# A recommendation tower on eight cores: the MLP's dense part and biases made at other places, second layer with the batch on partitions

**Profile.** One profiled execution on the slowest core, in us unless ns is written; L12 is line 12 of the kernel. 1 busy time (PEld: TensorE's weight loads), 2 busy tenths in 40 slices (PEclk: granted clock), 3 DMA queues, 4 the chain that ended last, 5 costly groups with the idle time before them and its releaser, 6 DMA issues.

```text
span 105.3 us, 1630 instructions; the slowest of 8 cores (102.2 to 105.3 us)
## 1 busy us (share of the span) xinstructions
PE 98.3 (93%) x459; PEld 75.5 (72%) x459; DVE 66.4 (63%) x213; ACT 59.2 (56%) x196; POOL 72.8 (69%) x71
## 2 busy tenths in 40 slices
PE   5999999999997719999999999999999999999991
PEld 4788796547664217667688887888888888888990
DVE  1004176474999239849898568988748897778111
ACT  3100114437697923279835697894588788886110
POOL 0277405778999998969989668785846889896000
PEclk9999999999999999999999999999999999999999
DMA  0883599911256512383111799400000000000000
GB/s 7 173 213 51 119 227 237 369 45 12 20 22 183 172 23 19 37 219 126 12 22 52 203 217 179 131 8 0 3 6 0 0 3 0 0 0 0 0 6 0
DMA packets 10460, 8.21 MB, mean 78 GB/s; under 512 B 4193, under 2 KB 8986, under 8 KB 10451
## 3 DMA queue, kind: packets, MB, share of 16 engines
q1 hardware_dynamic: 8909, 7.08, 27.9%
q0 software_dynamic: 672, 0.17, 3.3%
q10 hardware_dynamic: 870, 0.86, 3.2%
HBM read 7.91 MB, written 0.20 MB: 77 GB/s over the span
## 4 chain that ended last, share of the span: by engine, by line
PE 61%; DMA 24%; POOL 6%; issue 3%; SPq 2%; ACT 1%; DVE 1%; DVEq 0%
PE x_ps L411 9%; DMA far<-x_scratch 8%; PE ya L442 7%; PE ya L443 7%; PE ya L447 7%; PE yv L442 6%; PE yv L443 6%; PE yv L447 6%; POOL rows L330 6%; DMA rows<-table,ids_sb 6%; DMA w<-w_t 4%; PE x_bank L452 4%; DMA ids_in_sb<-ids_base 3%; DMA x_scratch<-rows 2%; PE yv L494 2%
## 5 line engine op out<-in xcount | busy, mean ns | idle before, releaser
L595 ACT ACTIVATE prod<-ya,x 128x128 f32<-128x128 f32 x160 | 45.9, 376 | 19.0 <-PE ya L447 9.6
L691 DVE SCALAR_TENSOR_TENSOR vacc<-yv,x,vacc 128x128 f32<-128x128 f32 x136 | 38.7, 344 | 9.4 <-PE yv L447 7.0
L351 POOL TENSOR_TENSOR pacc<-pacc,prod 128x512 f32<-128x512 f32 x23 | 29.6, 1288 | 6.5 <-ACT prod L595 4.7
L330 POOL DMA_INDIRECT rows<-table,ids_sb x21 | 24.2, 1153 | 9.5 <-ACT x_held L580 5.0
L411 PE MATMUL x_ps<-far,w1s 120*128 120x256 f32 (+1 forms) x70 | 15.8, 340 | 2.9 <-DVE far L660 2.9
L411 PEld LDWEIGHTS x_ps<-far,w1s 120*128 120x128 f32 x70 | 11.4, 190 | 7.6 <-DVE far L660 4.0
L442 PE MATMUL ya<-w_hi,x_hi 128*128 128x512 f32 x32 | 14.3, 447 | 0.0
L442 PE MATMUL yv<-w_hi,x_hi 128*128 128x512 f32 (+1 forms) x32 | 13.9, 433 | 0.0
L443 PE MATMUL ya<-w_lo,x_hi 128*128 128x512 f32 x32 | 12.6, 392 | 0.0
L447 PE MATMUL ya<-w_hi,x_lo 128*128 128x512 f32 x32 | 12.5, 391 | 0.0
L443 PE MATMUL yv<-w_lo,x_hi 128*128 128x512 f32 (+1 forms) x32 | 12.2, 382 | 0.0
(11 more groups left out here) (76 smaller groups left out, 101.0 us busy)
## 6 DMA issues: line engine op xcount, KB each, us to landing
far<-x_scratch SPq DMA_DIRECT2D x9, 280.0 KB
w<-w_t SPq DMA_DIRECT2D x9, 256.0 KB, 6.1
wt<-w_top SPq DMA_DIRECT2D x2, 512.0 KB
w<-w_both ACTq DMA_DIRECT2D x1, 480.0 KB, 6.2
w<-w_both ACTq DMA_DIRECT2D x1, 360.0 KB, 8.5
near<-x_scratch SPq DMA_DIRECT2D x3, 120.0 KB
rows<-table,ids_sb POOLq DMA_INDIRECT x21, 3.7
w<-w_t SPq DMA_DIRECT2D x1, 192.0 KB, 7.1
```

The source lines that it names most:

```text
L330: nc.gpsimd.indirect_dma_start(out=rows[u][0:n, j * D:(j + 1) * D], out_offset=None, in_=table, in_offset=bass.IndirectOffsetOnAxis(ap=ids ...
L351: nc.gpsimd.tensor_tensor(out, out, pr[:, j + 1, :], ALU.add).then_inc(added, 1)
L595: last = nc.scalar.activation(prod[:, tile % PROD_BUFS, k, j * S:(j + 1) * S], bank[:, j * S:(j + 1) * S], ACT.Copy, scale=x0_scalar(tile, ...
L691: nc.vector.scalar_tensor_tensor(out=half, in0=bank[:, j * S:(j + 1) * S], scalar=x0_scalar(tile, GM * g + j), in1=half, op0=ALU.mult, op1 ...
```

**Timings so far.**

| | us |
|---|---|
| time, median of 3 runs (lowest, highest) | 107.54 (106.77, 108.28) |
| profiled execution, its time | 107.09 |
| profiled execution, span of its slowest core | 105.3 |
| spans of the eight cores | 102.2 to 105.3 |
| busy: PE, DVE, ACT, POOL | 98.3, 66.4, 59.2, 72.8 |

**Task.**

```python
# e: 39 embedding rows of 16 per sample, gathered from 39 tables -> x0 [B, 39, 16]
def _cin_layer(x0, xk, W, b):
    out = jnp.einsum('bhd,bmd,shm->bsd', xk, x0, W) + b[None, :, None]
    return jax.nn.relu(out)
x1 = _cin_layer(x0, x0, W1, b1)          # 128 maps
x2 = _cin_layer(x0, x1, W2, b2)          # 128 maps
p1 = x1.sum(axis=-1); p2 = x2.sum(axis=-1)
z = jnp.concatenate([p1, p2], axis=-1)   # [B, 256]
h = jnp.concatenate([z, dense_ctx], axis=1)      # + 16 dense columns
h = jnp.maximum(h @ W_top1 + b_top1, 0.0)        # 272 -> 512
h = jnp.maximum(h @ W_top2 + b_top2, 0.0)        # 512 -> 256
y = h @ W_top3                                   # 256 -> 1
```

**Patch.** Four things are done together. The dense part of the MLP's first layer (`mlp_dense`) is computed within tile 1, right ahead of unit 2's layer 1, into the unused half of the bank `x1_ps`; ScalarE copies it to SBUF in tile 2 and, in the last tile, writes it into the PSUM regions on which the p1 and p2 matmuls then add (`seed_h1`). The second bias, broadcast to 64 partitions by its load, is written to PSUM by ScalarE (`seed_h2`) in place of a matmul. The second layer has the batch on partitions: four matmuls of 256 columns in place of eight of 64, after which one VectorE instruction does ReLU, multiplication by the third weights and the sum along the row, and one transpose puts the result on one partition. The p1 part is split in two halves, before and after the last sum. In tile 2 the sum of tile 1 comes at group 8 in place of 6, and unit 3's layer 1 begins at group 7 in place of 6; one gather of unit 4 comes two GpSimd additions later. The loads of the dense part are queued behind those of the layer-2 weights.

```diff
--- before.py
+++ after.py
@@ -87,7 +87,8 @@
     NEAR_AT = [None, 2, 0, 0]
     X0_AT = [4, 5, 4, 4]
     PAIRS_AT = [[4] * KT, [3, 3, 3, 3, 5, 5, 5], [1, 2, 4, 5, 7, 8, 9], [1, 2, 4, 5, 7, 8, 9]]
-    L1_AT = [[5, 5, 5, 6, 6, 6, 6], [5, 5, 6, 6, 7, 7, 8]] + [[6, 7, 8, 10, 11, 12, 13]] * 2
+    L1_AT = [[5, 5, 5, 6, 6, 6, 6], [5, 5, 6, 6, 7, 7, 8], [7, 8, 9, 10, 11, 12, 13],
+             [6, 7, 8, 10, 11, 12, 13]]
     RELU_AT = [7, 8, 14, 14]
     LO_AT = [8, 8, 15, 15]
     P1_AT = 1
@@ -100,16 +101,23 @@
     HELD = [UNIT_START[u] < max(SPLIT_FROM) for u in range(UNITS)]
     HELD_TILES = sum(n for n, held in zip(UNIT_TILES, HELD) if held)
 
-    LATE_GATHERS = [(2, 1, 1, 1, 0, 0)] * 2
-
-    FOLD_AT, X2_AT, P2_AT = 6, 7, 9
-    assert TB * D == P and all(at <= FOLD_AT for at in T_AT)
+    LATE_GATHERS = [(2, 1, 1, 1, 0, 0), (2, 1, 1, 0, 0, 1)]
+
+    FOLD_AT = [None] + [8 if tile == 2 else 6 for tile in range(1, TILES)]
+    X2_AT = [None] + [at + 1 for at in FOLD_AT[1:]]
+    P2_AT = 9
+
+    DENSE_UNIT, HOLD_AT = 2, (2, 4)
+
+    SEED_AT = (3, 5)
+    assert (a_before[LAST] + 2) % A_RING == A_RING - 2 and (v_before[LAST] + 3) % V_RING == 0
+    assert TB * D == P and all(at <= min(FOLD_AT[1:]) for at in T_AT)
 
     WARM_COLS = 256
     WARM_UPS = (15, 2, 2)
 
     HID1, HID2 = w_top1.shape[1], w_top2.shape[1]
-    C1, C2 = HID1 // P, HID2 // P
+    C1 = HID1 // P
     DENSE = dense_t.shape[0]
 
     CHUNK = 2 * GM * S
@@ -166,10 +174,12 @@
         wt1 = sb("wt1", [P, 2, HID1])
         wt1_dense = sb("wt1_dense", [DENSE, HID1])
         wt2 = sb("wt2", [P, C1, HID2])
-        wt3 = sb("wt3", [P, C2])
-        bt2 = sb("bt2", [1, HID2])
+        wt3 = sb("wt3", [BATCH, HID2])
+        bt2 = sb("bt2", [BATCH, HID2])
+        h1_dense = sb("h1_dense", [P, C1 * BATCH])
         hid1 = sb("hid1", [P, C1, BATCH])
-        hid2 = sb("hid2", [P, C2, BATCH])
+        hid2 = sb("hid2", [BATCH, HID2])
+        y_col = sb("y_col", [BATCH, 1])
         y_sb = sb("y_sb", [1, BATCH])
 
         yv = [pb(f"yv{i}", [P, GM * S]) for i in range(V_RING)]
@@ -188,11 +198,14 @@
         assert all(len(x) == KT for x in far_bank_of)
         far_banks_before = [0, len(FAR_BANKS[0])]
 
+
+
         HALF = C1 // 2
-        h1_v_ps, h1_a_ps = x1_ps[:, 0:HALF * BATCH], near_ps[:, 0:HALF * BATCH]
+        h1_v_ps, h1_a_ps = x1_ps[:, 0:HALF * BATCH], ya[A_RING - 2][:, 0:HALF * BATCH]
+        dense_ps = x1_ps[:, C1 * BATCH:2 * C1 * BATCH]
         h1_ps = [(h1_v_ps, h1_a_ps)[c // HALF][:, c % HALF * BATCH:(c % HALF + 1) * BATCH] for c in range(C1)]
         idle_ps = ya[A_RING - 1][:, 0:WARM_COLS]
-        h2_ps = yv[0][:, 0:C2 * BATCH]
+        h2_ps = yv[0][0:BATCH, 0:HID2]
         y_ps = x2_bank[0:1, 256:256 + BATCH]
 
         ids_in = sem("ids_in")
@@ -200,6 +213,11 @@
         w1_in = [sem(f"w1_in{i}") for i in range(len(W1_PARTS))]
         w2_in = [sem(f"w2_in{c}") for c in range(len(w2_chunks))]
         mlp_in = sem("mlp_in")
+        dense_in = sem("dense_in")
+        dense_full = sem("dense_full")
+        dense_held = sem("dense_held")
+        h1_seeded = sem("h1_seeded")
+        h2_seeded = sem("h2_seeded")
         warm_set = sem("warm_set")
         routes_in = sem("routes_in")
         spread_in = sem("spread_in")
@@ -239,7 +257,7 @@
         h1_a = sem("h1_a")
         h1_v = sem("h1_v")
         h2_full = sem("h2_full")
-        h2_set = sem("h2_set")
+        y_summed = sem("y_summed")
         y_full = sem("y_full")
         y_set = sem("y_set")
         y_stored = sem("y_stored")
@@ -308,15 +326,15 @@
             sp.wait_ge(first_rows[0][FIRST_GATHERS - 1], 16)
             for g in range(NG):
                 load_w2(sp, g)
+            sp.dma_start(dense[:], dense_t).then_inc(dense_in, 16)
+            sp.dma_start(wt1_dense[:], w_top1[2 * P:2 * P + DENSE, :]).then_inc(dense_in, 16)
             for u in range(LAID_OUT, UNITS):
                 spread_factors(u, store_rows(u))
                 if u == UNITS - 1:
-                    sp.dma_start(dense[:], dense_t).then_inc(mlp_in, 16)
                     sp.dma_start(wt1[:], w_top1[0:2 * P, :].rearrange("(k p) n -> p k n", p=P)).then_inc(mlp_in, 16)
-                    sp.dma_start(wt1_dense[:], w_top1[2 * P:2 * P + DENSE, :]).then_inc(mlp_in, 16)
                     sp.dma_start(wt2[:], w_top2.rearrange("(k p) n -> p k n", p=P)).then_inc(mlp_in, 16)
-                    sp.dma_start(wt3[:], w_top3).then_inc(mlp_in, 16)
-                    sp.dma_start(bt2[:], b_top2.rearrange("(a n) -> a n", a=1)).then_inc(mlp_in, 16)
+                    sp.dma_start(wt3[:], w_top3.partition_broadcast(BATCH)).then_inc(mlp_in, 16)
+                    sp.dma_start(bt2[:], b_top2.partition_broadcast(BATCH)).then_inc(mlp_in, 16)
             sp.wait_ge(y_set, 1)
             sp.dma_start(y_out.rearrange("b a -> a b"), y_sb[:]).then_inc(y_stored, 16)
             sp.wait_ge(y_stored, 16)
@@ -403,6 +421,8 @@
 
             def layer1(u, t):
                 pe.wait_ge(pairs_done, u * KT + t + 1)
+                if t == 0 and u == DENSE_UNIT + 1:
+                    pe.wait_ge(dense_held, 1)
                 if t == 0 and u == 1:
                     pe.wait_ge(x1_done, 1)
                 elif t == 0 and u:
@@ -467,37 +487,41 @@
                 add_blocks(vacc[:, tile % 2], 2, final=True).then_inc(x2_full, 1)
 
             def mlp_dense():
-                pe.wait_ge(mlp_in, 16 * 6)
-                pe.wait_ge(p1_done, UNITS)
-                pe.wait_ge(lo_done, UNITS - 1)
+
+                pe.wait_ge(dense_in, 32)
+                pe.wait_ge(p1_done, DENSE_UNIT)
+                pe.wait_ge(lo_done, DENSE_UNIT - 1)
                 for c in range(C1):
-                    nc.tensor.matmul(h1_ps[c], wt1_dense[:, c * P:(c + 1) * P], dense[:], start=(c % HALF == 0),
-                                     stop=False, skip_group_check=True)
-
-            def mlp():
-                for c in range(C1):
+                    last = nc.tensor.matmul(dense_ps[:, c * BATCH:(c + 1) * BATCH], wt1_dense[:, c * P:(c + 1) * P],
+                                            dense[:], start=(c == 0), stop=(c == C1 - 1), skip_group_check=True)
+                last.then_inc(dense_full, 1)
+
+            def mlp_p1(half):
+                if half == 0:
+                    pe.wait_ge(mlp_in, 16 * 4)
+                    pe.wait_ge(p1_done, UNITS)
+                pe.wait_ge(h1_seeded, half + 1)
+                for c in range(half * HALF, (half + 1) * HALF):
                     nc.tensor.matmul(h1_ps[c], wt1[:, 0, c * P:(c + 1) * P], p1_t[:], start=False, stop=False,
                                      skip_group_check=True)
-                for c in range(C2):
-                    nc.tensor.matmul(h2_ps[:, c * BATCH:(c + 1) * BATCH], bt2[:, c * P:(c + 1) * P],
-                                     warm[0:1, 0:BATCH], start=(c == 0), stop=False, skip_group_check=True)
+
+            def mlp():
                 pe.wait_ge(p2_done, TILES)
                 for c in range(C1):
                     nc.tensor.matmul(h1_ps[c], wt1[:, 1, c * P:(c + 1) * P], p2_t[:], start=False, stop=True,
                                      skip_group_check=True).then_inc(h1_full, 1)
+                pe.wait_ge(h2_seeded, 1)
                 for k in range(C1):
                     if k < HALF:
                         pe.wait_ge(h1_v, 1)
                     else:
                         pe.wait_ge(h1_a, 1)
-                    for c in range(C2):
-                        last = nc.tensor.matmul(h2_ps[:, c * BATCH:(c + 1) * BATCH], wt2[:, k, c * P:(c + 1) * P],
-                                                hid1[:, k, :], start=False, stop=(k == C1 - 1), skip_group_check=True)
+                    last = nc.tensor.matmul(h2_ps, hid1[:, k, :], wt2[:, k, :], start=False, stop=(k == C1 - 1),
+                                            skip_group_check=True)
                 last.then_inc(h2_full, 1)
-                pe.wait_ge(h2_set, 1)
-                for c in range(C2):
-                    last = nc.tensor.matmul(y_ps, wt3[:, c:c + 1], hid2[:, c, :], start=(c == 0), stop=(c == C2 - 1))
-                last.then_inc(y_full, 1)
+
+                pe.wait_ge(y_summed, 1)
+                nc.tensor.transpose(y_ps, y_col[:], eye[0:BATCH, 0:BATCH]).then_inc(y_full, 1)
 
             pe.wait_ge(warm_set, 1)
             warm_up(WARM_UPS[0])
@@ -550,13 +574,16 @@
                             pe.wait_ge(x0_set, 2)
                         lay_far(1, FAR_AT.index(g))
                     if u + 1 < UNITS:
+                        if u + 1 == DENSE_UNIT and at == L1_AT[u][0]:
+                            mlp_dense()
                         for t in range(KT):
                             if at == L1_AT[u][t]:
                                 layer1(u + 1, t)
-                    if tile and g == FOLD_AT:
+                    if tile and g == FOLD_AT[tile]:
                         sum_tile(tile - 1)
```

(40 more changed lines are left out.)

**Forecast.** TensorE was taken to bound the kernel from 39.2 us to its end, after a 2.9 us hole. Gains of 0.4 + 0.6 + 0.23 less 0.15, about 1.1 us of 107.54, gave 106.4 us, range 105.5 to 107.3.

**After the run.** Slower: a run takes 1.2% more time than it did.

The changed kernel took 108.08 us (median of 20 runs, 106.9 to 110.99), the kernel before 108.00 us (20 runs, 105.71 to 110.83). The ratio is 1.0121, with a 95% interval of 1.0076 to 1.0166: slower by a little over one per cent. The ratio compares only runs within 1.5% of the fastest of each kernel, and the kernel before had five runs under 107.3 us in 20, the changed one a single run; over all runs the medians differ by 0.08 us. In neither reading is there a gain. In every one of the changed kernel's 20 runs at least one of the eight cores had a mean granted clock of 0.985 or less.

The account below looks back on a forecast made before the run.

Parts of the forecast that it names:

- the forecast gain of 1.1 us: Whole kernel: 0.4 + 0.6 + 0.23 - 0.15, about 1.1 us of 107.54 us, all from the kernel's end.
- only reorder work of an engine that doesn't wait: Tile 2: the later sum and layer 1 were given zero cost, TensorE having no wait from 39.2 us on.
- The last sum's transposes: Kernel's end: they can start about 0.4 us earlier, as GpSimd's last addition ends at 96.56 and they began at 97.09.
- ScalarE's two extra copies in the last tile: Last tile: they may delay ScalarE's products, and so GpSimd, by 0.1 to 0.2 us; 0.15 us was subtracted.
- The p2 matmuls: Kernel's end: without p1 and bias matmuls holding them, they follow the last reduction within about 0.1 us, gaining 0.6 us.
- Layer 2 as four products of 256 columns: Kernel's end: 0.43 us each like layer 1's piece, 1.72 us in place of 1.95 us, a gain of 0.23 us.
- The steps after it: After layer 2: VectorE's step doubles its row length, the last TensorE step shrinks to one transpose; taken to cancel.
- a way to the slow side: Tiles 1 or 2: late loads or ScalarE copy make TensorE wait, copies outweigh the tail's gain; about 108.3 us.
- The dense part in the hole: Tile 1: four dense matmuls go into TensorE's 2.9 us idle wait for unit 2's factors and cost nothing there.

**Why the prediction was wrong.**

The prediction was 106.4 us, one per cent faster; measured was a ratio of 1.0121 (1.0076 to 1.0166), at 108.08 us against 108.00 us.

**The main cause: the later sum and layer 1 in tile 2 give back what the tail gains.** The change shortened the end of the kernel, from the last layer-2 matmul to the issue of the store, from 8.03 to 7.28 us on the slowest core of each profile. But by itself, put into the kernel before, the later sum (with the later layer 1 and one moved gather) made the kernel 110.34 us against 108.51 us beside it, and each core's span 1.29 us longer. With only that part taken out of the changed kernel it took 107.14 us against 108.20 us of before (ratio 0.984, 0.974 to 0.993), where the whole change beside it took 107.67 us, its mean span 0.38 us under that of before with an interval that holds zero (-1.0 to 0.25). A core's mean span was 0.79 us shorter without the later sum (0.2 to 1.4), and 1.17 us shorter than that of the kernel before (0.9 to 1.45). So of the forecast gain of 1.1 us the tail brought 0.75 us, and the later sum took about that much away.

**The step that failed** was the sentence that the later sum and layer 1 "only reorder work of an engine that doesn't wait", with a price of zero. It came from the waits of one core, the slowest of the profile, on which unit 2's factors had come late (a wait of 2.9 us until 39 us) and no wait was left in tile 2. On the seven other cores of the same profile TensorE did wait in tile 2 at 46 to 51 us, 0.4 to 2.4 us in all, for VectorE's products and GpSimd's sums. There VectorE is the slow engine, and the time at which it frees a PSUM bank was the same with either order (2.03 us after it has made `w_lo`, on core 0 with the early and with the late sum). TensorE work ahead of that point fills the stop and costs nothing, work behind it is paid. The change moved a piece of layer 1, 0.43 us, from ahead of it to behind, and on the three cores of eight on which they stood ahead (2, 4 and 7) the transposes too, 0.33 us. With the late sum alone core 0 stopped once for 1.93 us, where it had stopped for 0.44 and 0.76 us.

Even the slowest core, on which nothing waited in tile 2, lost by it: the changed kernel's slowest core has a new stop of 0.47 us there. From the start of tile 1's last layer-2 group to the start of tile 3's last it took 18.63 us (47.47 to 66.10 us), before 18.42 us (45.20 to 63.62 us). The shortest such stretch of any core is 18.62 to 18.65 us in the four profiles with the late sum, and 18.18 to 18.42 us in the four with the early one. So zero was too low even for the cores that waited least. Other cores of a profile must be read for such a claim, since each run another core is the last.

**A fall of the clock was missing from the sum.** The prediction had no term for it. In the profiled run of the changed kernel the slowest core's granted clock fell to 0.5 after its wait of 2.94 us, and two steps took 1.71 and 1.67 us in place of 0.86 and 0.87 us, 1.65 us lost; its span of 107.0 us stands against 105.3 us of before: 1.65 us more for the clock, 0.57 us more since its factors came later (layer 1 of unit 2 began at 39.73 and not at 39.16 us), 0.21 us more in tiles 2 and 3, 0.75 us less for the tail. Such falls came with the early sum too (on three cores of eight with the new tail alone), so this one is not by itself an effect of the late sum. The joined stop in tile 2 may make more of them, but that is not shown: over the eight cores of four profiles with the late sum the clock fell at that stop on 6 of 32 cores, four of them in one profile, and over four profiles with the early sum, the kernel before among them, on 1 of 32. The loss does not need them: the changed kernel's second profile has no fall in tile 2, and its cores took 19.6 us on the mean for the stretch of tiles 2 and 3, against 18.8 us in the profile with the early sum beside it. Such means of one profile scatter, though: without the dense part in tile 1 it is 19.5 us with the late and 19.9 us with the early sum. The length of a stop alone does not say whether a fall follows: of two stops of 1.90 us one was followed by one and one was not.

**The tail: right in kind, too large in size.** 1.1 us was forecast, 0.75 us came. Term by term, on the slowest cores:

- The last sum's transposes were to move up by 0.4 us. They start 1.15 us after the last layer-2 matmul in place of 1.30 us, 0.15 us earlier. GpSimd's last addition, which now holds them, ends 1.10 us after that matmul in place of 0.83 us; ScalarE's two extra copies in the last tile, put at 0.15 us in the forecast, stand ahead of the products that GpSimd waits for. That the copies are the reason was not run by itself, but with the dense part and its copies put back the addition ended at 0.83 us again.
- The p2 matmuls were to follow the reduction at once, 0.6 us. They now start 0.05 us behind it in place of 0.63 us; they themselves take 0.1 us longer. From the ReLU's start to layer 2's first matmul it is 1.88 us in place of 2.36 us: 0.48 us. This step held nearly.
- Layer 2 as four products of 256 columns was to take 1.72 us in place of 1.95 us. The chain has 1.93 us for it, and from its first matmul to VectorE's start it is 1.95 us in place of 2.04 us: hardly a gain. The price of 0.43 us for a product was taken from layer 1's pieces, and here it is 0.48 us.
- The steps after it were let cancel, and did: VectorE's grew from 0.30 to 0.42 us, the last TensorE step shrank from 0.40 to 0.23 us.

With the dense part and the sum put back and only the new tail left, the tail took 7.88 us. So of 0.75 us about 0.6 us is the dense part's new place, and 0.15 us all the rest.

The forecast also named a way to the slow side that would give about 108.3 us: the dense part's loads or ScalarE's copy of it come late, TensorE waits for them ahead of layer 1, and the copies cost more than the tail gains. The measured 108.08 us is near that number by chance. In neither profile of the changed kernel did TensorE wait for those loads or that copy on any core, and the tail gained 0.75 us.

**The dense part in the hole** of tile 1 was right: TensorE does it in 1.1 us, from 35.69 us on in the slowest core, ahead of a wait of 2.94 us. With it at the end again, and the sum early in both, a core's mean span was 0.81 us longer. Its small matmuls are not needed for a fall of the clock: with the late sum and no dense work in tile 1 the clock fell between 36 and 46 us on three cores of eight.

**Open** stays which of the three parts of the late sum costs most (the gather, layer 1 and the sum were only moved together), and why unit 2's factors come on some cores 3 us later than on others. In the profiles of both kernels the core on which they came last is the slowest one.

**What to carry to other kernels.**

Where one engine runs ahead of another, the point at which it must wait is set by the other engine: fill the time ahead of it with work that can be had early, and do not move work from ahead of it to behind, even if the profile of the slowest core shows no wait there. Read the waits of all cores before calling a move free, because the slowest core of one run is the one that a late load has hit, and its waits hide the usual ones. A long stop may also be followed by a clock at half speed, which on one core here cost 1.65 us, more than the whole gain; whether several short stops of the same sum are safer, these runs suggest but do not show.

**What the runs showed of the hardware.**

A fall of the clock in the middle cost the slowest core of the changed kernel 1.65 us, with a mean clock of 0.984 over its span; other cores with one fall show the same mean, which makes about 1.7 us an estimate for them (1.6% of 105 us). The falls in tiles 1 and 2 came in or after stops, but not with all: five stops of 1.49 to 1.86 us in tile 2 in one run of the changed kernel were followed by none.

The clock also fell while TensorE worked without a wait. In the kernel before, four of eight cores had a clock of 0.5 during the last matmuls, those of 64 columns; core 5:

```profile
96.00:98.00 2.00, 2.00 (x17) 1.91 (x17) 0.29 (x1) 0.28 (x1) 0.00 (x0) 1.00 0.00 0
98.00:100.00 2.00, 1.88 (x10) 1.69 (x9) 0.08 (x1) 0.00 (x0) 0.00 (x0) 0.51 0.03 8
```

With the second layer at 256 columns and its bias no longer a matmul the clock held until the last matmul: in each of the six profiles that have both the tail is equally long on all eight cores, to 0.06 us. Which of the two holds it was not run alone, so that the narrow matmuls are the reason is not shown. Before, it took 8.30 to 9.19 us on the four cores with the fall and 8.03 us on the others; in the changed kernel it takes 7.3 us. So between these two profiles the tail was shortened most, by up to 1.9 us, on cores that were not the last.
